# A state-space layer with a ternary feed-forward layer on eight cores: the x half as a stage of its own, output tiles interleaved with the first feed-forward pass

**Trace summary.** One profiled execution on the slowest core, in us unless ns is written; L12 is line 12 of the kernel. 1 busy time (PEld: TensorE's weight loads), 2 busy tenths in 40 slices (PEclk: granted clock), 3 DMA queues, 4 the chain that ended last, 5 costly groups with the idle time before them and its releaser, 6 DMA issues.

```text
span 1627.4 us, 23415 instructions; the slowest of 8 cores (1584.6 to 1627.4 us)
## 1 busy us (share of the span) xinstructions
PE 1278.5 (79%) x8148; PEld 789.7 (49%) x8148; DVE 888.2 (55%) x1449; ACT 829.8 (51%) x1118; POOL 94.9 (6%) x165
## 2 busy tenths in 40 slices
PE   2685899789985987866888966553698898888977
PEld 1272445565444754543655623442575566466433
DVE  1177402432045435443443444798798889889842
ACT  1334544668971323332343443786666677577531
POOL 0000000000010111111100010000000000000000
PEclk9767899798997997988999987898799999999989
DMA  9544566787365364556544575543001101110011
GB/s 274 190 155 134 188 230 215 216 244 195 97 165 141 88 170 137 117 162 128 122 137 152 169 189 177 154 155 117 1 1 53 66 14 29 50 52 27 27 65 65
DMA packets 86961, 206.31 MB, mean 127 GB/s; under 512 B 8471, under 2 KB 50759, under 8 KB 82668
## 3 DMA queue, kind: packets, MB, share of 16 engines
q0 software_dynamic: 26224, 113.78, 22.8%
q1 hardware_dynamic: 60620, 91.02, 20.7%
HBM read 170.99 MB, written 33.79 MB: 126 GB/s over the span
## 4 chain that ended last, share of the span: by engine, by line
PE 43%; DMA 17%; DVE 15%; issue 11%; ACT 11%; SPq 3%; DVEq 0%; ACTq 0%; POOLq 0%
PE psum L902 12%; PE psum L743 9%; PE psum L866 9%; DMA b_gz<-s_sz 7%; DMA f_wr<-w_in_t 4%; PE psum L653 3%; PE psum L700 3%; DMA f_xr<-x_rev_t 2%; DMA b_wca<-w_t 2%; DVE b_h L1364 2%; PE psum L803 2%; PE psum L775 1%; DVE f_xt L1229 1%; DVE b_ev L1309 1%; DVE f_xl L1236 1%
## 5 line engine op out<-in xcount | busy, mean ns | idle before, releaser
L866 PE MATMUL psum<-b_xq,b_w1q 128*128 128x257 f16 x2048 | 256.6, 279 | 91.0 <-DVE b_ev L1309 79.1
L866 PEld LDWEIGHTS psum<-b_xq,b_w1q 128*128 128x128 fp8e4 x2048 | 199.0, 100 | 158.5 <-issue 118.4
L902 PE MATMUL psum<-b_w2q,b_hq 128*128 128x512 fp8e4 x1024 | 242.1, 385 | 12.3 <-DVE b_x2t L1400 12.3
L902 PEld LDWEIGHTS psum<-b_w2q,b_hq 128*128 128x128 f16 x1024 | 101.4, 99 | 117.5 <-issue 19.7
L1275 DVE SCALAR_TENSOR_TENSOR b_y<-psum,c_dsb,b_gz 128x256 f32<-128x256 f32 (+1 forms) x64 | 30.8, 482 | 181.1 <-DMA b_gz<-s_sz 96.2
L1635 ACT ACTIVATE b_hs<-b_hs,c_cw 128x512 f32<-128x512 f32 x128 | 92.0, 719 | 57.1 <-DVE b_hs L1324 57.1
L1593 ACT ACTIVATE b_yh<-b_y 128x256 bf16<-128x256 f32 (+1 forms) x64 | 26.2, 410 | 163.0 <-DVE b_y L1275 155.4
L1321 DVE SCALAR_TENSOR_TENSOR b_hs<-b_ev,c_cw,b_hs 128x512 f32<-128x512 f32 x128 | 95.1, 743 | 18.3 <-ACT b_hs L1629 18.2
L1324 DVE SCALAR_TENSOR_TENSOR b_hs<-b_ev,c_cw,b_hs 128x512 f32<-128x512 f32 x128 | 96.1, 751 | 14.4 <-DVE b_hs L1321 1.4
L743 PE MATMUL psum<-f_xh,b_wxh 128*128 128x256 bf16 (+1 forms) x512 | 75.4, 295 | 22.4 <-DVE b_y L1275 22.4
L1629 ACT ACTIVATE b_hs<-b_ev,c_cw 128x512 f32<-128x512 f32 x128 | 90.1, 707 | 4.7 <-DVE b_ev L1309 4.7
(11 more groups left out here) (225 smaller groups left out, 2067.8 us busy)
## 6 DMA issues: line engine op xcount, KB each, us to landing
f_xr<-x_rev_t POOLq DMA_DIRECT2D x15, 2048.0 KB, 10.7
f_pk<-w_t POOLq DMA_DIRECT2D x16, 1024.0 KB, 7.8
b_wca<-w_t POOLq DMA_DIRECT2D x32, 512.0 KB, 4.9
b_wcb<-w_t POOLq DMA_DIRECT2D x32, 512.0 KB, 7.0
b_wck<-w_t POOLq DMA_DIRECT2D x16, 1024.0 KB, 5.2
f_xt<-xo_t SPq DMA_DIRECT2D x5, 1640.0 KB, 9.2
s_sz<-f_o SPq DMA_DIRECT2D x40, 205.0 KB, 5.1
f_lab<-s_logat SPq DMA_DIRECT2D x16, 512.0 KB, 6.7
```

The costliest lines, as they stand in the source:

```text
L866: e.matmul(psum[:, o:o + 257], sb_w1q.ap()[:, k * DH + mh * 128:k * DH + mh * 128 + 128], x[:, c:c + 257], start=k == 0, stop=k == KD - 1) ...
L902: e.matmul(ps[4 + (t % 2) * 2 + half], sb_hq[i].ap()[:, kh * 128:kh * 128 + 128], sb_w2q.ap()[:, kh * D + half * 512:kh * D + half * 512 + ...
```

**Starting point.**

| what | us |
|---|---|
| time, median of 3 runs | 1585.81 (1584.13 to 1591.16) |
| span of the profiled execution, its slowest core (core 5) | 1627.4 |
| spans of the 8 cores in it | 1584.6 to 1627.4 |
| first matmul of an x item starts | 483.0 |
| first and last gating of an x block (VectorE) start | 514.8, 937.1 |
| last residual layernorm starts (first pass over its row) | 994.0 |
| first evacuation of the feed-forward, pass 0, starts | 1018.8 |
| first hidden activation of pass 0 is quantized | 1141.4 |
| last hidden block of pass 3 is evacuated | 1519.4 |

**Reference program.**

```python
# x: (2, 8192, 1024); layer = LN, attn, LN + residual, then LN, ffn, LN + residual
xn = layernorm(x) * ln_g + ln_b
x_proj, z = split(xn @ W_in.T + b_in); z = silu(z)            # W_in: (2048, 1024)
B_proj = x_proj @ W_B.T * dt.mean()                           # 16 states
x_mean = causal_conv(B_proj, A_mean)                          # over all earlier rows
y = (x_mean @ W_C.T + D_skip * x_proj) * z
attn = y @ W_out.T + b_out + xn0                              # W_out: (1024, 1024)
x2 = x + layernorm(attn)
# ffn: both weights ternary, both activations int8 per row
q1 = act_quant(layernorm(x2)); h = q1 @ ternary(w1).T         # w1: (4096, 1024)
h = silu(depthwise_conv1d(h, conv_w, conv_b))                 # 3 taps along the rows
f = act_quant(h) @ ternary(w2).T                              # w2: (1024, 4096)
out = x2 + layernorm(f)
# ternary(w) = clip(round(w / mean|w|), -1, 1) * mean|w|
```

**Modification.** The x half runs as a stage of its own, in the same 410-row units as the z half (40 items). Its gated result in two bf16 parts stays on chip for all 2050 rows, laid out by output tile. The normalized x lies unit by unit. Products come first for four items, before the state term is added. The loads of z have six buffers and stand ahead of everything else in their queue. The z-half stage sums |w2| in place of |w1|; |w1| is summed in its last ten groups and in the first 22 items, and 20 of the 32 chunks of w2 are made ternary between the other items. Then the output tiles run, with the other 12 chunks of w2 and all of w1 made ternary beside them, w1 straight into its place on chip (its layout in DRAM changes to suit), w2 over a scratch tensor. From tile 7 on the hidden blocks of feed-forward pass 0 are computed between the two halves of a tile and behind it, up to four a tile, with their convolution, SiLU and maximum. Passes 1 to 3 are as before.

```diff
-NU = 8
+NIT = NTC * KD
+NGZ, NYF = 6, 4
 WU = 256
-WV = WU + 2
-NIT = NU * KD
+FIRST = 7
...
+ABS1_AT = {30 + c: c for c in range(10)}
+ABS1_IN = {q: 10 + q for q in range(22)}
+AT_WSUM1 = 24
+NW2 = 20
+W2_IN = {20 + c: c for c in range(NW2)}
+LATE = ([[(2, NW2 + 2 * t), (2, NW2 + 1 + 2 * t), (1, t)] for t in range(6)]
+        + [[(1, c) for c in range(6 + 3 * t, min(9 + 3 * t, NCC))] for t in range(9)])
...
+    def out_pair(t):
+
+        return (t % 2) * 2 if t <= FIRST else 0
+
+    def mh_between(t):
+
+        return range(4 * (t - FIRST) - 2, 4 * (t - FIRST)) if FIRST < t < 15 else range(0)
+
+    def mh_behind(t):
+        g = 4 * (t - FIRST)
+        return range(g, g + 2) if FIRST <= t < 15 else range(KH - 2, KH) if t == 15 else range(0)
...
 # TensorE
-        for q in range(KD):
+        for q in range(4):
             t_item(e, q)
+        for q in range(4):
+            t_state(e, q)
+        for q in range(4, NIT):
+            t_item(e, q)
+            t_state(e, q)
...
         for t in range(NT):
-            u, h = unit_of(t), tile_rows(t)
-            for q in items_of(t):
-                t_item(e, q)
...
             for half in range(2):
+                t_out(e, t, half)
+                for mh in (mh_between(t), mh_behind(t))[half]:
+                    t_mh(e, 0, mh)
...
+    def t_out(e, t, half):
+        h, b = tile_rows(t), out_pair(t)
+        if half == 0:
+            e.wait_ge(*GT_V.at("lo", unit_of(t) * KD + KD - 1))
+            if t > 1:
+                e.wait_ge(*LN_V.at("y4", t - 1 if t > FIRST + 1 else t - 2))
...
 # VectorE
-        for t in range(NT + 1):
-            items = list(items_of(t)) if t < NT else []
-            if items:
-                v_gate(e, items[0])
-            v_wtern(e, t, 0)
-            if t:
-                v_ln1(e, t - 1)
...
+        for q in range(NIT):
             v_gate(e, q)
             if q:
                 v_gatelo(e, q - 1)
+            if q in WO_AT:
+                v_wlo(e, WO_AT[q])
...
+            if q in W2_IN:
+                v_round(e, 2, W2_IN[q])
+        v_gatelo(e, NIT - 1)
+        for t in range(NT):
+            row = LATE[t] if t < len(LATE) else []
+            work = [*mh_behind(t), *mh_between(t + 1)]
+            v_ln1(e, t)
+            for x in row[0:1]:
+                v_round(e, *x)
+            for g in work[0:1]:
+                v_mh(e, 0, g)
+            v_ln2(e, t)
+            for x in row[1:2]:
+                v_round(e, *x)
+            for g in work[1:2]:
+                v_mh(e, 0, g)
+            v_quant(e, t)
+            for g in work[2:3]:
+                v_mh(e, 0, g)
+            for x in row[2:4]:
+                v_round(e, *x)
+            for g in work[3:4]:
+                v_mh(e, 0, g)
...
     def v_gatelo(e, q):
-        u = q // KD
-        if u > 1:
-            e.wait_ge(*GT_T.at("mm", 2 * u - 3))
+        n, mo = divmod(q, KD)
         e.wait_ge(*GT_A.at("hi", q))
-        e.tensor_tensor(y_at(sb_yl, q), y_slot(q, unit_cols(u)), y_at(sb_yh, q), op=ALU.subtract
-                        ).then_inc(*GT_V.up("lo", q))
+        for c, t, i, nt, m in y_pieces(n):
+            e.tensor_tensor(y_ap(1, mo, t, i, nt, m), yf_ap(q, c, t, nt, m), y_ap(0, mo, t, i, nt, m), op=ALU.subtract
+                            ).then_inc(*GT_V.up("lo", q))
```

More of the change, by code:

```diff
@@ new lines, in y_pieces, with y_ap @@
+    def y_pieces(n):
+        out, c = [], n * TC
+        while c < (n + 1) * TC:
+            t, i = divmod(c, 128)
+            nt = min(((n + 1) * TC - c) // 128, 16 - t) if i == 0 else 0
+            m = nt * 128 if nt > 0 else min(128 - i, (n + 1) * TC - c)
+            out.append((c - n * TC, t, i, max(nt, 1), 128 if nt > 0 else m))
+            c += m
+        return out
+    def y_ap(part, mo, t, i, nt, m):
+        if t == 16:
+            return caps(sb_yb, 16 * YTILE + part * KD * 2 + mo * 2 + i, [[YW, 128], [1, m]])
+        return caps(sb_yb, t * YTILE + part * KD * 128 + mo * 128 + i, [[YW, 128], [YTILE, nt], [1, m]])
@@ L491, in sync @@
                     e.dma_start(out=sb_xm32.ap()[16 * g:16 * g + 16, :], in_=s_xm).then_inc(*XMLD.dma())
-        for q in range(4):
+                for q in range(3):
+                    s_gz(e, q)
+        for q in range(3, NIT):
             s_gz(e, q)
[L494 to L505, removed]
+            if q == AT_BOUT:
+                e.wait_ge(*WS_V.at(15))
+                e.dma_start(out=sb_bo.ap(), in_=d_bout).then_inc(*BOLD.dma())
+        e.wait_ge(*GT_T.at("item", NIT - 1))
+        s_xown(e, 0)
+        e.wait_ge(*WO_V.end())
+        s_xown(e, 1)
+        for t in range(1, NT + 3):
+            if t == NT:
+                e.wait_ge(*GT_T.at("mm", 16))
+                for k in range(2):
+                    e.wait_ge(*WQST[k].end())
+                for j in range(8):
+                    e.dma_start(out=sb_w2q.ap()[:, j * 4096:(j + 1) * 4096], in_=s_wq[:, j * 4096:(j + 1) * 4096]
+                                ).then_inc(*W2QLD[j].dma())
+            if t <= NT:
                 h = tile_rows(t - 1)
@@ L511, in sync @@
                     s_xown(e, t + 1)
[L512 to L522, removed]
+            if t == 16:
+                e.wait_ge(*F_T.at("mm", 0, KH - 1))
+                e.wait_ge(*XQST.at(4))
+                s_xqld(e, 1)
+            if t >= 8 and ((t - 3) % 2 == 1 or t - 3 == 16):
                 s_xqst(e, (t - 3) // 2)
[L524 to L527, removed]
         e.wait_ge(*XQST.end())
@@ L712, in tensor @@
+        t_xqt(e, 15)
+        t_kred(e, 0)
+        t_kbc(e, 0)
+        t_xqt(e, 16)
+        t_rbc(e, 1)
+        for w in range(1, 4):
+            t_ffn1(e, w)
+            t_ffn2(e, 4 * w - 2, 0)
+            for kh in range(18):
+                t_ffn2_step(e, 4 * w - 2, 1, kh)
             t_kred(e, w)
-            if w:
-                for kh in range(18, 27):
-                    t_ffn2_step(e, 4 * w - 2, 1, kh)
+            for kh in range(18, 27):
+                t_ffn2_step(e, 4 * w - 2, 1, kh)
@@ L718, in tensor @@
                 t_rbc(e, w + 1)
-            if w:
-                for kh in range(27, KH):
-                    t_ffn2_step(e, 4 * w - 2, 1, kh)
-                for half in range(2):
-                    t_ffn2(e, 4 * w - 1, half)
+            for kh in range(27, KH):
+                t_ffn2_step(e, 4 * w - 2, 1, kh)
+            for half in range(2):
+                t_ffn2(e, 4 * w - 1, half)
         for t in range(12, 16):
@@ L745, in t_item @@
         if q == 0:
             e.wait_ge(*ST_V.end())
-        e.matmul(out, sb_wcs.ap()[:, mo * 128:(mo + 1) * 128], sb_xms.ap()[:, c:c + n], start=False, stop=True
-                 ).then_inc(*GT_T.up("item", q))
+        e.matmul(item_bank(q)[:, 0:TC], sb_wcs.ap()[:, mo * 128:(mo + 1) * 128], sb_xms.ap()[:, n * TC:n * TC + TC],
+                 start=False, stop=True).then_inc(*GT_T.up("item", q))
+    def t_out(e, t, half):
[4 more added lines that the diff above has]
+                e.wait_ge(*LN_V.at("y4", t - 1 if t > FIRST + 1 else t - 2))
+        if t == 1 and half == 1:
+            e.wait_ge(*GT_V.at("gate", NIT - 1))
+        out = ps[b + half][0:h, :]
+        e.matmul(out, sb_on.ap()[:, 0:h], sb_bo2.ap()[:, half * 512:half * 512 + 512], start=True, stop=False
+                 ).then_inc(*GT_T.up())
+        for pi in range(3):
+            wo = (sb_wol if pi == 1 else sb_woh).ap()
+            for k in range(KD):
+                e.matmul(out, y_of(pi // 2, t, k), wo[:, k * D + half * 512:k * D + half * 512 + 512],
+                         start=False, stop=pi == 2 and k == KD - 1).then_inc(*GT_T.up("mm", t))
@@ L838, in t_rbc, with t_mh @@
                      start=True, stop=True).then_inc(*F_T.up("rbc", w))
-    def t_ffn1(e, w):
-        x = sb_xq.ap()
-        if w == 0:
-            e.wait_ge(*LN_V.at("y4", 16))
-            t_rbc(e, 0)
-        e.wait_ge(*XQLD[w % 2].at(w))
+    def t_mh(e, w, mh):
+        x, b = sb_xq.ap(), ffn_bank(w, mh)
+        if w == 0:
+            e.wait_ge(*QW_A.at("tern", 1, mh))
+        if mh == 0 and w == 0:
+            e.wait_ge(*LN_A.at("xq_next"))
+            e.wait_ge(*F_A.at("rbc", 0))
+        elif mh == 1 and w == 0:
+            e.wait_ge(*LN_V.at("y4", FIRST))
+        elif mh == 0:
+            e.wait_ge(*K_A.at("kbc", w - 1))
+            e.wait_ge(*XQLD[w % 2].at(w))
+        elif mh == 1:
+            e.wait_ge(*F_A.at("rbc", w))
+        else:
+            e.wait_ge(*F_V.at("ev", w, mh - 2))
+        for k in range(KD):
+            for half in range(2):
+                c = k * WX + half * 257
+                o = b * 512 + 255 + half * 257
+                e.matmul(psum[:, o:o + 257], w1_at(mh, k), x[:, c:c + 257], start=k == 0, stop=k == KD - 1
+                         ).then_inc(*F_T.up("mm", w, mh))
@@ L862, in t_ffn1 @@
-            for k in range(KD):
-                for half in range(2):
-                    c = k * WX + half * 257
```

(148 more changed lines are left out.)

590 lines of the change are left out of this document (247 added, 343 removed).

**Forecast.** Of 658 us before pass 0 quantizes, TensorE's columns fill far less; the rest is waiting. Items to 685 us plus 289 of tiles start quantization near 975, not 1141; less 10 to 15 us of gain: 1435 us, 8 in 10 within 1400 to 1475.

**After the run.** Change in run time: -5.9%.

The changed kernel takes 1495.2 us (1493.44 to 1496.83, 4 runs) against 1588.49 us beside it (1584.13 to 1612.3, 4 runs; without the one of 1612.3 it would be 1585.8): 0.941 of the time before, 95% interval 0.939 to 0.944, so 93 us faster. The forecast was 1435 us. In some executions of any of these kernels one half of the chip (cores 0 to 3 or 4 to 7) runs some per cent longer than the other, and where that blurs a comparison the cores of the other half are compared.

A forecast was written before the change was run, and what follows sets the result against it.

The forecast's parts named there:

- The z waits: Mixed stage before the change: gating waits 91 us for z loads, which stand in the queue behind stores of other tiles.
- The failed step: End of the changed stage: pass 0 is quantized from about 975 us instead of 1141.
- The new stage: Items run to about 685 us, then output tiles with pass 0 take 289 us, until quantization at about 975.
- The x items: Four items run by 515 us; the other 36 take about 4.7 us each, to about 685 us.
- Tiles 0 to 6: Output tiles without hidden blocks: near TensorE's 10.7 us and a chain of turns with ScalarE, 12 us each, 84 together.
- Tiles 7 to 13: Output tiles with hidden blocks of pass 0: VectorE sets them, 23 us each with some idling, 161 together.
- The last three tiles: End of the output tiles, ahead of pass 0's quantization: about 44 us.
- the 10 to 15 us that the prediction kept in reserve: Taken off the forecast gain for contention and for a w2 reload that shows.
- Interleaving pass 0: Pass 0 among the output tiles: its first layer costs TensorE 55 us of columns, and TensorE waits 57 us for VectorE there.

**Why the direction was right and the size was not.**

**The main cause of the gain: z loads that stood behind a wait.** The kernel before mixed the x items with the output tiles, and its sync engine issued the z loads behind a wait for each tile's residual row. In one such place VectorE came to a gating 1.5 us after the loads were issued and stood there for 6.8 us, ScalarE stood behind VectorE, and TensorE behind ScalarE for 9.3 us. With those loads left out, the kernel before ran in 0.962 of its time, 60 us less; the whole change gives 0.941, 93 us. With the loads kept and the last one of each tile issued ahead of that wait, the profiled execution took 1550.3 us against 1592.3 to 1597.2, and TensorE was busy 293.7 of 299 us of the stage in place of 305.0 of 345 us. Over all runs of that kernel the ratio is 0.985, but in four of its five executions that is the time of cores 4 to 7, for a reason that stays open; cores 0 to 3, steady over all five, give 0.967. The order is therefore the cause of most of what the loads cost, on those four cores. The change removes the wait by giving the x items a stage of their own, six z buffers and a list in which the loads wait for no tile; its gating waits for TensorE alone. Which of the three does it there was not tried.

**The z waits, forecast at 91 us, were right in kind.** The prediction named their queue order as the main waste. Its 91 us came from a core that was slower than the median time; a core whose span agrees with the median shows 37 us that the profile calls z waits and 18 us that it puts down to output matmuls on which a gating does not wait. Together they are the 55 us by which the stage shortened once the loads were gone. The slow core's 91 us and its span, 43 us longer, go together, so it seems to have been slow by these very waits.

**The failed step: subtracting from a time that the trace does not belong to.** The prediction read the start of quantization, 1141 us, from the slowest core of a profiled execution with a span of 1627.4 us, and took the difference to its new stage off a time of 1586 us. A core of the same execution with a span of 1584.6 us starts to quantize at 1096 us. 45 us of the forecast gain of about 151 were never in the time to be reduced (40 us by another core, with 1586.2 us and a start at 1100.9). All eight cores end 484 to 489 us after that start, so the start moves with the span. This is the largest single term of the 58 us by which the forecast gain was too large.

**The new stage was also longer than its sum.** The x items were right: 40 of them end at 674 us, and the first tile is evacuated at 685 us, as forecast. Then:

- Tiles 0 to 6, forecast at 12 us each, take 14.1 to 14.3, the first 15.4: 100 us, not 84. VectorE is busy 73.5 of 100.4 us and TensorE 85.9. The row goes back and forth between VectorE and ScalarE, and each turn shows as a wait. Two waits of ScalarE and one of VectorE in six tiles (700 to 785 us; us in total, times, longest):

```profile
ACT t_sc L1614 <- DVE t_sc L1157: 13.8, 6, 2.5
ACT t_sc L1623 <- DVE t_sc L1168: 12.2, 6, 2.9
...
DVE b_y L1163 <- ACT b_y L1618: 7.1, 5, 1.4
```

- Tiles 7 to 13 take 167 us, forecast 161. The forecast that VectorE would set them was half right. Over tiles 7 to 15 VectorE is busy 84% of the time, ScalarE 82% and TensorE 83%. With 3.4 us of VectorE's work left out of each tile, it shortened by 1.7 us only. With 35 of the 36 table loads gone, nine tiles shortened by 12 us. The prediction did not see those loads: SiLU and the square root need different tables, and the new order puts them next to each other.
- The last three tiles take 65 us, forecast 44. Tile 16 has two rows and costs the whole chain of turns, from 993.9 to 1008.5 us, with TensorE at work for 2 us of them. Then ScalarE waits for a store of 128-row tiles to free a buffer, ahead of the evacuation on which all quantization depends:

```profile
1009.56 1.00 ACT L1701 ACTIVATE b_xqs<-psum 128x1024 f16<-128x1024 f16 x1
1016.85 0.18 ACT L1701 ACTIVATE b_xqs<-psum 128x16 f16<-128x16 f16 x1 [6.29 <-DMA s_xq<-b_xqs]
1016.93 0.60 ACT L1744 ACTIVATE b_kbc<-psum 128x512 f32<-128x512 f32 x1
```

Together quantization starts at 1017.6 us and not at 975, or near 988 with the 10 to 15 us that the prediction kept in reserve: 30 us on core 5, 20 on core 3 (1007.4 us).

**Interleaving pass 0 was worth far less than it looks.** The prediction counted 55 us of TensorE's columns and 57 us of its waiting in pass 0 as time to be won. With the interleaving undone and all else kept, the kernel took 0.946 of the time before, not 0.941: 7 us. Behind the tiles pass 0 is bound by VectorE (busy 78.8 of 85 us of it), and the tiles alone keep VectorE busy for 73.5 of 100.4 us as well. So, as I read it, only VectorE's idle time in the tiles could be filled, and the table loads took part of that back: without them the mixed tiles are 12 us shorter.

**A gain that was not forecast.** Passes 1 to 3 shrank by 15 us, since a tile's statistics no longer stand ahead of the last maximum and that maximum is taken once. With that order put back the three passes lasted 13.7 us longer again, and the kernel took 0.947 of the time before. The prediction took them as unchanged, and so did the description of the change, which is wrong there; the edit sat in a function that the diff only seemed to rearrange.

**The terms.** 45 us (wrong trace) and 30 us (longer stage), less 15 us (passes 1 to 3), are 60 us against the 58 us missed. What the runs account for of the 93 us: 60 for z waits, 7 for interleaving, 9 to 14 for the ends of the passes. These come from separate runs and need not add up exactly. The remaining 12 to 17 us were not isolated; the first x matmul starts 2 to 9 us earlier on the cores looked at, and four products are made ahead of the state term, but no run shows what either is worth.

**What to carry to other kernels.**

Before you subtract a stage from a time, take its boundaries from a core whose span agrees with that time. Look for loads that are issued behind a wait for another tile's result: the trace shows it as a store and a burst of loads right behind it, and moving them is a small edit. Before two stages are interleaved to hide one engine's work, add up the other engines' work in both: where the same engine binds both, expect little more than its idle time.

**What the runs showed of the hardware.**

A table load takes 1.283 us on ScalarE, and the next activation starts 0.01 us behind its end (core 5 of the changed kernel):

```profile
864.53 0.71 ACT L1714 ACTIVATE b_hs<-b_ev,c_cw 128x512 f32<-128x512 f32 x1
...
865.26 1.28 ACT L1720 ACT_TABLE_LOAD   x1
866.55 0.72 ACT L1720 ACTIVATE b_hs<-b_hs,c_cw 128x512 f32<-128x512 f32 x1
```

The Trainium skill, ScalarE: Activation LUTs, section "What ACT_TABLE_LOAD costs", gives the same 1283 ns and adds 1380 ns of drain for each switch. The trace agrees with the first and shows no such drain: from the end of one activation to the start of the next are 1.31 us. The Trainium skill, ScalarE: Activation LUTs, section "Table sets: the hidden batching unit", says to batch activations by table set. The run without SiLU agrees, with 12 us for 35 loads less; but with pass 0 behind the tiles, where the batching gives 2 loads for 36, the kernel was 7 us slower, since it lost the overlap.

The Trainium skill, DMA: Bandwidth & Descriptors, section "Anatomy of one DMA — SWDGE (gpsimd) path", says of DMAs issued by GpSimd that a semaphore wait happens on the issuing sequencer before dispatch. The sync engine's rows above show the same for its own: four z loads leave between 675.68 and 678.84 us, behind the store that had to wait for its row, though the last of their four buffers had been free since the gating at 671.2 us.

The hole on TensorE cost more than its length. The granted clock was 1.00 ahead of it, 0.68 within it and 0.86 over the 14 us behind it, and the first eight matmuls of 256 columns after it took 1.91 us, later ones 1.04 (before, core 3). From their start to the next start are 1.70 and 0.88 us, the lower level (1.2 GHz) and the upper (2.4 GHz):

```profile
686.87 1.91 PE L743 MATMUL psum<-f_xh,b_wxh 128*128 128x256 bf16 x8
...
691.09 1.04 PE L743 MATMUL psum<-f_xh,b_wxh 128*128 128x256 bf16 x8
```

In the same stage the clock was 0.95 before, and 1.00 without the z loads or with them ahead of the wait. So part of the 55 us is clock that came back with the waits gone. An estimate from TensorE's busy time in that stage, 305.0 us before, 290.0 without the loads and 293.7 with them ahead: 11 to 15 us.
